# The second attention of a two-layer kernel: new orders of work for its five queues

**Profile.** One profiled execution on the slowest core, in us unless ns is written; L12 is line 12 of the kernel. 1 busy time (PEld: TensorE's weight loads), 2 busy tenths in 40 slices (PEclk: granted clock), 3 DMA queues, 4 the chain that ended last, 5 costly groups with the idle time before them and its releaser, 6 DMA issues. The chain is left out here.

```text
span 1055.0 us, 25389 instructions
## 1 busy us (share of the span) xinstructions
PE 894.6 (85%) x8803; PEld 580.0 (55%) x8803; DVE 784.4 (74%) x1785; ACT 733.9 (70%) x1523; POOL 651.1 (62%) x650
## 2 busy tenths in 40 slices
PE   2779998845799998469999999999999989689986
PEld 1346666632444444116777777677777766544565
DVE  7857886655766667789889898889989976467541
ACT  2257778858855555569999999899999976461132
POOL 4134454433277887359889888888998872211525
PEclk9889999976799999679999999999999998779888
DMA  7402111022000000064555555655555650150250
GB/s 275 99 2 32 19 16 16 1 61 111 9 23 22 22 23 1 1 119 85 90 85 91 82 90 92 91 92 92 91 93 91 92 86 8 39 237 1 73 140 25
DMA packets 177615, 71.66 MB, mean 68 GB/s; under 512 B 156536, under 2 KB 174439, under 8 KB 176686
## 3 DMA queue, kind: packets, MB, share of 16 engines
q1 hardware_dynamic: 176072, 67.49, 32.1%
q0 software_dynamic: 1440, 2.82, 0.7%
HBM read 26.44 MB, written 8.77 MB: 33 GB/s over the span
## 5 line engine op out<-in xcount | busy, mean ns | idle before, releaser
L1883 DVE TENSOR_REDUCE e_neg_max<-e_row_scores 128x1 f32<-128x512 f32 x256 | 167.1, 683 | 32.2 <-PE e_row_scores L1619 31.6
L1561 POOL TENSOR_TENSOR e_p_lo<-e_probs,e_p_hi 128x1024 f16<-128x1024 f32 x64 | 136.1, 2127 | 66.4 <-ACT e_p_hi L1786 37.2
L1786 ACT ACTIVATE e_p_hi<-e_scores 128x512 f16<-128x512 f32 x256 | 145.7, 598 | 1.7 <-PE e_scores L1640 1.5
L406 POOL TENSOR_TENSOR b_p_lo<-b_probs,b_p_hi 128x512 f16<-128x512 f32 x64 | 73.9, 1154 | 96.9 <-ACT b_probs L557 96.0
L1639 PE MATMUL e_scores<-e_q_stack,e_k_stack 128*128 128x256 f16 x512 | 122.5, 273 | 3.2 <-DVE e_p_lo L1890 2.0
L1640 PE MATMUL e_scores<-e_q_high,e_k_high 128*128 128x256 f16 x512 | 122.1, 272 | 0.0
L800 POOL TENSOR_TENSOR c_h_lo<-c_hidden,c_h_hi 128x512 f16<-128x512 f32 x68 | 78.6, 1156 | 52.7 <-ACT c_h_hi L1008 51.4
L1661 PE MATMUL e_mix<-e_v_cols,e_p_hi 128*128 128x65 f16 x1024 | 108.2, 193 | 2.4 <-DVE e_attended L1902 1.4
L1662 PE MATMUL e_mix<-e_v_cols,e_p_hi 128*128 128x64 f16 x1024 | 108.4, 196 | 0.0
L1663 PE MATMUL e_mix<-e_v_cols,e_p_lo 128*128 128x65 f16 x1024 | 107.9, 192 | 0.0
L1619 PE MATMUL e_row_scores<-e_k_high,e_q_high 65*128 65x512 f16 x256 | 87.0, 387 | 20.1 <-DMA e_q_high<-e_q_stack 19.4
(11 more groups left out here) (398 smaller groups left out, 2693.2 us busy)
## 6 DMA issues: line engine op xcount, KB each, us to landing
e_k_high<-e_k_stack SPq DMA_DIRECT2D x64, 128.0 KB
e_q_high<-e_q_stack SPq DMA_DIRECT2D x32, 128.0 KB
w<-in_w SPq DMA_DIRECT2D x2, 2048.0 KB, 10.3
c_w<-in_w SPq DMA_DIRECT2D x17, 192.0 KB, 2.4
placed_scratch<-in_no_rows SPq DMA_DIRECT2D x1, 2313.0 KB, 18.8
a_mask_q<-in_mask_q SPq DMA_DIRECT2D x4, 512.0 KB, 7.9
a_mask_k<-in_mask_k SPq DMA_DIRECT2D x1, 2048.0 KB, 14.0
parts_scratch<-a_parts SPq DMA_DIRECT2D x8, 256.0 KB, 2.3
```

Source lines behind the costliest of these rows:

```text
L1561: nc.gpsimd.tensor_tensor(p_lo[q % 2][1][:], probs[:], p_hi[q % 2][1][:], ALU.subtract).then_inc(lo_done[1], 1)
L1786: act.activation(p_hi[q % 2][head][:, at, :], bank[:], ACT.Exp).then_inc(exp_done, 1)
L1883: dve.tensor_reduce(neg_max[q % 2][:, i % 4:i % 4 + 1], row_scores[n % RBANKS][:], AX.X, ALU.max, negate=True).then_inc(max_done, 1)
```

**Old kernel.**

| what | before |
|---|---|
| median of 3 runs | 1052.38 us (1045.96 to 1055.06) |
| the profiled execution: own time | 1056.8 us |
| its span in the trace | 1055.0 us |
| busy: TensorE, VectorE, ScalarE, GpSimd | 894.6, 784.4, 733.9, 651.1 us |
| mean granted TensorE clock | 0.929 |

**Task.**

```python
def _L1_xattn_ref(x, latents, mask, ln_x_g, ln_x_b, ln_l_g, ln_l_b, qn_g, kn_g, Wq, Wkv, Wout, bout):
    ...
    xn = layernorm(x, ln_x_g, ln_x_b)
    ln = layernorm(latents, ln_l_g, ln_l_b)
    q = (ln @ Wq).reshape(b, m, h, d).transpose(0, 2, 1, 3)
    kv = jnp.concatenate([xn @ Wkv, ln @ Wkv], axis=1)
    kv = kv.reshape(b, n + m, 2, h, d)
    k = kv[:, :, 0].transpose(0, 2, 1, 3)
    v = kv[:, :, 1].transpose(0, 2, 1, 3)
    qn = rmsnorm(q, qn_g) * scale
    kn = rmsnorm(k, kn_g)
    sim = jnp.einsum('bhid,bhjd->bhij', qn, kn)
    ...
    sim = jnp.where(padded_mask[:, None, None, :], sim, max_neg)
    attn = jax.nn.softmax(sim.astype(jnp.float32), axis=-1).astype(sim.dtype)
    out = jnp.einsum('bhij,bhjd->bhid', attn, v)
    out = out.transpose(0, 2, 1, 3).reshape(b, m, h * d)
    return out @ Wout + bout
```

**Change tried.** All event lists of the second attention are replaced: the cycle, the opening, and, new, a closing list for units 14 and 15, whose events are taken out of the cycle. The events, with their instructions and waits, are the same; the lists of SyncE's queue still hold six turns and six copies per unit. Below are the whole cycle, and of the opening and closing lists those for SyncE and (closing) TensorE; the others are reordered in the same way.

```diff
...
 
 CYCLE = {
     "PE": (
-        "r8 k1<< w5> r9 s0 m1 s1 k2<< r10 r11 k3<< w6> s2 w7> m2 q0<< q1<< s3 s4 w0 s5 a2> r12 r13 a3> s6 v0< o0> r14 s7 "
-        "r15 v1< w1 s8 s9 s10 m3 r0< r1< a0 v2< r2< w2 v3< r3< s11 s12 w3 r4< s13 m0< k0<<< r5< r6< s14 a1 s15 w4 r7<"
+        "s0 s1 k0<< r8 w6> r9 a2> r10 m1 s2 w7> s3 r11 r12 a3> k1<< r13 k2<< s4 k3<< s5 s6 m2 r14 r15 q0<< q1<< w0 s7 o0> "
+        "w1 s8 s9 s10 m3 a0 w2 w3 s11 v0< r0< r1< v1< r2< s12 r3< s13 w4 r4< r5< m0< s14 v2< v3< s15 r6< w5 r7< a1"
     ),
     "ACT": (
-        "k1<< f15> m1 h0 h1 f0 k2<< k3<< f1 m2 f2 q0<< h2 q1<< h3 f3 h4 a2> f4 a3> ln0<< ln1<< ln2<< h5 v0< f5 h6 f6 "
-        "hi0<< f7 v1< h7 h8 h9 m3 f8 f9 a0 v2< hi1<< f10 h10 v3< f11 h11 h12 f12 m0< h13 k0<<< f13 h14 h15 a1 f14"
+        "h0 h1 k0<< f0 f1 m1 h2 a2> f2 f3 h3 a3> k1<< k2<< k3<< h4 m2 f4 q0<< h5 h6 f5 q1<< h7 f6 f7 ln0<< ln1<< ln2<< h8 "
+        "h9 m3 f8 h10 f9 f10 a0 h11 v0< f11 hi0<< hi1<< v1< h12 h13 f12 m0< f13 h14 v2< v3< f14 f15 h15 a1"
     ),
     "DVE": (
-        "r8 r9 k1<< n2> r10 r11 L0 k2<< k3<< L1 n3> q0<< gain0<< gain1<< q1<< clamp0<< L2 r12 r13 v0< L3 r14 o0> r15 n0 "
-        "v1< r0< r1< L4 L5 r2< r3< v2< v3< r4< n1 L6 r5< r6< k0<<< r7< L7"
+        "r8 r9 L0 r10 n3> r11 L1 k0<< r12 k1<< r13 k2<< r14 k3<< L2 gain0<< r15 q0<< q1<< L3 clamp0<< gain1<< o0> n0 L4 "
+        "n1 L5 r0< r1< r2< r3< v0< v1< r4< L6 r5< v2< L7 v3< r6< n2 r7<"
     ),
     "POOL": (
-        "low0< hi2< hi3< P2> low1< low2< low3< hi4< P3> norm5< hi5< low4< low5< P0 nw0<< norm0<< norm1<< norm2<< norm3<< "
-        "P1 norm4<<"
+        "low0< hi2< low1< low2< P3> hi3< norm4< low3< hi4< norm5< low4< hi5< low5< P0 P1 nw0<< norm0<< norm1<< norm2<< "
+        "norm3<< P2"
     ),
     "SP": (
-        "turn0< turn1< mask0< m1 turn2< turn3< copy0< copy1< turn4< turn5< m2 copy2< copy3< copy4< copy5< m3 m0<"
+        "turn0< turn1< m1 turn2< turn3< copy0< turn4< turn5< m2 copy1< copy2< copy3< copy4< copy5< mask0< m3 m0<"
     ),
 }
 
 OPENING = {
...
     "SP": (
-        "mask0.0 turn0.0 turn1.0 turn2.0 turn3.0 copy0.0 copy1.0 turn4.0 turn5.0 copy2.0 copy3.0 copy4.0 copy5.0 turn0.1 "
-        "turn1.1 m0.0 copy0.1 copy1.1 turn2.1 turn3.1 m1.0 m2.0 turn4.1 turn5.1 mask0.1 copy2.1 copy3.1 copy4.1 copy5.1 "
+        "turn0.0 turn1.0 turn2.0 turn3.0 copy0.0 turn4.0 turn5.0 copy1.0 copy2.0 copy3.0 copy4.0 copy5.0 mask0.0 mask0.1 "
+        "turn0.1 turn1.1 m0.0 turn2.1 m1.0 turn3.1 copy0.1 turn4.1 copy1.1 turn5.1 copy2.1 copy3.1 copy4.1 m2.0 copy5.1 "
         "m3.0 m0.1"
+    ),
+}
+CLOSING = {
+    "PE": (
+        "s0.14 s1.14 s2.14 r8.14 r9.14 m1.14 a2.13 r10.14 r11.14 r12.14 w6.13 r13.14 w7.13 m2.14 r14.14 s3.14 r15.14 "
+        "a3.13 v0.15 s4.14 s5.14 w0.14 s6.14 o0.13 s7.14 s8.14 w1.14 m3.14 s9.14 s10.14 a0.14 v1.15 v2.15 s11.14 w2.14 "
+        "w3.14 r0.15 r1.15 v3.15 r2.15 s12.14 r3.15 r4.15 r5.15 m0.15 s13.14 s14.14 r6.15 r7.15 w4.14 s15.14 w5.14 s0.15 "
+        "r8.15 a1.14 r9.15 m1.15 s1.15 s2.15 r10.15 r11.15 w6.14 s3.15 w7.14 m2.15 a2.14 r12.15 s4.15 s5.15 r13.15 r14.15 "
+        "s6.15 w0.15 a3.14 r15.15 s7.15 s8.15 m3.15 s9.15 w1.15 s10.15 w2.15 s11.15 s12.15 w3.15 a0.15 s13.15 s14.15 "
+        "w4.15 s15.15 w5.15 o0.14 w6.15 a1.15 a2.15 w7.15 a3.15 o0.15"
+    ),
+    "ACT": (
...
+    "SP": (
+        "turn0.15 turn1.15 turn2.15 copy0.15 m1.14 turn3.15 m2.14 turn4.15 turn5.15 copy1.15 copy2.15 copy3.15 copy4.15 "
+        "copy5.15 mask0.15 m3.14 m0.15 m1.15 m2.15 m3.15"
     ),
 }
 
...
 
 
 
-    first = []
-    for text in OPENING.get(engine, "").split():
-        event, unit = text.split(".")
-        first.append(word(event)[:2] + (int(unit),))
+    def listed(table):
+        events = (text.split(".") for text in table.get(engine, "").split())
+        return [word(event)[:2] + (int(unit),) for event, unit in events]
+
+    first = listed(OPENING)
     cycle = [word(text) for text in CYCLE[engine].split()]
-    out, seen = list(first), set(first)
+    last = listed(CLOSING)
+    out, seen = list(first), set(first + last)
     for turn in range(min(lag for _, _, lag in cycle), UNITS + max(lag for _, _, lag in cycle)):
         for name, i, lag in cycle:
             u = turn - lag
```

More of the change, by code:

```diff
@@ L1273 @@
     "PE": (
[4 rows of a table removed]
[4 rows of a table added]
     ),
     "ACT": (
[5 rows of a table removed]
[5 rows of a table added]
     ),
     "DVE": (
[5 rows of a table removed]
[5 rows of a table added]
     ),
     "POOL": (
-        "nw0.0 bias0.0 bias1.0 bias2.0 bias3.0 nw0.1 norm0.1 norm1.1 norm2.1 low0.1 low1.1 norm3.1 hi2.1 hi3.1 norm4.1 "
-        "low2.1 low3.1 hi4.1 norm5.1 hi5.1 low4.1 low5.1 P0.0 nw0.2 norm0.2 norm1.2 P1.0 norm2.2 norm3.2 norm4.2"
+        "nw0.0 bias0.0 bias1.0 nw0.1 norm0.1 norm1.1 norm2.1 norm3.1 hi2.1 hi3.1 low0.1 low1.1 low2.1 norm4.1 norm5.1 "
+        "hi4.1 low3.1 low4.1 hi5.1 bias2.0 low5.1 bias3.0 P0.0 nw0.2 norm0.2 norm1.2 P1.0 norm2.2 norm3.2 P2.0"
     ),
     "SP": (
-        "mask0.0 turn0.0 turn1.0 turn2.0 turn3.0 copy0.0 copy1.0 turn4.0 turn5.0 copy2.0 copy3.0 copy4.0 copy5.0 turn0.1 "
-        "turn1.1 m0.0 copy0.1 copy1.1 turn2.1 turn3.1 m1.0 m2.0 turn4.1 turn5.1 mask0.1 copy2.1 copy3.1 copy4.1 copy5.1 "
+        "turn0.0 turn1.0 turn2.0 turn3.0 copy0.0 turn4.0 turn5.0 copy1.0 copy2.0 copy3.0 copy4.0 copy5.0 mask0.0 mask0.1 "
+        "turn0.1 turn1.1 m0.0 turn2.1 m1.0 turn3.1 copy0.1 turn4.1 copy1.1 turn5.1 copy2.1 copy3.1 copy4.1 m2.0 copy5.1 "
         "m3.0 m0.1"
+    ),
+}
+CLOSING = {
[7 rows of a table added]
+    ),
+    "ACT": (
[5 rows of a table added]
+    ),
+    "DVE": (
[4 rows of a table added]
+    ),
+    "POOL": (
+        "hi2.15 low0.15 low1.15 norm4.15 hi3.15 low2.15 P3.13 low3.15 hi4.15 norm5.15 low4.15 hi5.15 low5.15 P0.14 P1.14 "
+        "P2.14 P3.14 P0.15 P1.15 P2.15 P3.15"
+    ),
+    "SP": (
+        "turn0.15 turn1.15 turn2.15 copy0.15 m1.14 turn3.15 m2.14 turn4.15 turn5.15 copy1.15 copy2.15 copy3.15 copy4.15 "
+        "copy5.15 mask0.15 m3.14 m0.15 m1.15 m2.15 m3.15"
     ),
@@ L1329, in program @@
             out.append((name, i, u))
-    return out
+    return out + last
 MISC = ("k", "q", "v", "o", "m", "a")
```

**Estimate beforehand.** The prediction took TensorE to set the pace in the second attention, with ScalarE close behind. It summed 11 - 3 + 4 = 12 us off 1052.4, giving 1040 us, between 1030 and 1053.

**Effect.** Run time went down by 1.0%.

| what | before | after |
|---|---|---|
| median of 17 runs each | 1054.25 us (1045.96 to 1063.20) | 1042.58 us (1036.22 to 1047.36) |
| ratio of after to before | | 0.9896, 95% interval 0.9876 to 0.9915 |
| the profiled execution: own time | 1056.8 us | 1039.2 us |
| its span in the trace | 1055.0 us | 1037.4 us |
| busy: TensorE, VectorE, ScalarE, GpSimd | 894.6, 784.4, 733.9, 651.1 us | 894.4, 781.7, 739.2, 649.1 us |

By the ratio the change made the kernel 1.04% faster, 11.0 us, between 9.0 and 13.1 by the interval. The two profiled executions lie 17.6 us apart: that of before took 2.6 us more than its median, that of after 3.4 less.

A forecast was written before the change was run, and what follows sets the result against it.

The forecast's parts named there:

- steady term: Steady units of the second attention: two thirds of TensorE's 16.7 us idle time goes, 11 us, less about 3 taken back.
- closing term: Last two units: mixing them saves 4 us of the 3.3 and 1.7 us waits and the 0.66 clock.
- TensorE sets the pace: Second attention, 480 to 860 us: TensorE busy 363.3 us, idle 16.7, almost all one wait for copies; ScalarE busy 359.7.
- later work ahead of this row score: Steady order: two weighings and a score now precede the first row score, 1.9 us per unit against a 1.4 us wait.
- this place alone carries the gain: Steady units: the work now ahead of the first row score, 1.9 us per unit, alone exceeds the mean copy wait.
- The give-back: Second attention: ScalarE, GpSimd and scores waiting for row maxima take back about 3 us of the 11 saved.
- The opening: First units of the second attention: the new opening order was put at no gain or loss.
- The way to the other side: Scores wait 1.5 us for row maxima in 16 units: 24 us lost, 12 saved, 1064 us; slower by over 1%: 0.08.

**Why the prediction came out right, and where its terms were off.**

The prediction was 1040 us, a gain of 12 us on 1052.4; measured were 1042.6 against 1054.3 in the same runs, a gain of 11.0 us by the ratio (9.0 to 13.1). The main cause of the measured outcome is the reordering of the whole cycle together with the closing list. The cycle takes TensorE's wait for the copies out of the steady units: 15.1 us in 12 waits before, 1.0 in 3 after, from 480 to 850 us. The closing list mixes the last two units. Taken singly, the new cycle (with its opening, without the closing list) gave 8.8 us and the closing list alone 8.4; together 11, as both shorten the same tail. That the total came within 1 us is in part luck: the steady term was somewhat too high, the closing term too low, and a cost of the opening was left out.

That TensorE sets the pace, its idle time nearly all one wait, that of the first row score for the unit's copies: right as to the wait, half right as to the pace. In 350 us of steady units TensorE idled 15.0 us before the change, but ScalarE idled only 16.8. With only the row score moved in the old cycle (in the lists of TensorE and VectorE), TensorE's idle time fell to 8.1 us, ScalarE's only to 14.0, and the unit hardly got shorter; with the whole change they are 3.3 and 4.6. So the unit most likely gets shorter only as far as ScalarE's idle time goes too; no run changed ScalarE's list by itself to show it.

That later work ahead of this row score would cover the wait: right, and shown. With the row score put back in its old place in the new cycle, the wait came back at 2.1 us per unit and the kernel took 1088 us, 3.2% above the one before. Seen from that place, the copies land no sooner than before.

That this place alone carries the gain: this is where the argument was thin. With only this move made in the old cycle, the copy wait vanished, but 0.6 us per unit of waiting for row maxima appeared on TensorE, and the time fell by 0.26% (interval 0.55% less to 0.03% more). In this placement the move alone did not bring the gain; the new cycle, with all five lists, did.

The steady term, 11 us less 3 that other engines take back: about right in sum, wrong in its parts. In three traces with the new cycle twelve steady units took 322.2 to 322.8 us, in three with the old one 326.2 to 330.1; the means differ by 6.2 us. In two of those three old traces some 2.6 us of this are one unit that ran in part at a lower clock. The waiting was read too high: the 18.4 us reach to 880 us and hold the 3.3 us wait of the last units, which the closing term counts again, beside an idle time of 16.7 us read to 860; the steady stretch held 15.1. Of these 14.1 us went, more than the two thirds expected, but only about half of that came out as time: the wait was 1.2 us per unit, and the unit fell by 0.5 to 0.6, to 26.9 us. The give-back, put at 3 us, was about 7. The matmul count in 350 us of steady units rose by 2.1% while TensorE's busy time rose by 3.5%, so part of the wait most likely became short stalls that the busy time hides, with ScalarE now busy 98.7% of that stretch.

The closing term, 4 us from mixing the last two units: mis-sized, and in part laid to the wrong list. The tail from the 13th output addition to the last is 11.8 us shorter in the traces (75.2 to 63.4). With the closing list left out, the new cycle still shortens it by 7.6 us (67.6): the wait of 3.3 us for the copies and the clock of 0.66 from 870 to 880 us, which the forecast gave to the closing list, are gone there already (the wait is 0.9 us, the clock 1.00). By an estimate from these rows the two make 6.7 us, 3.3 of waiting and 3.4 of lost clock (10 us at 0.66). The old cycle with only the row score moved has a tail of 68.4 us and no such fall of the clock either, which fits. The closing list is worth a further 4.2 us in the traces, the size forecast, though only 2.2 by the timed ratios. Alone in the old cycle, it gives nearly all of the shortening (64.9).

The opening, put at nothing: a cost up to the first output addition, of a size at the end that stays open. From the attention's first projection to the first addition the traces with the new opening take 78.5 to 78.9 us, those with the old one 75.3 to 76.8. The new opening alone made the old kernel 0.24% slower (interval 0.03% faster to 0.50% slower), and with the old opening the changed kernel was timed at 0.9845 of the one before, against 0.9896 with the new. But to the last addition the traces of the changed kernel with either opening differ by only 0.7 us.

The way to the other side, scores waiting for row maxima that stand behind the mask rows in the transfer queue: it did not come. Scores waited 0.2 us in all for them from 480 to 880 us.

**What to carry to other kernels.**

A wait that a trace names is rarely worth its length: taking 1.2 us of waiting out of each unit gave 0.5 to 0.6 us of time, and moving only the waiting instruction gave almost nothing. Before counting on such a wait, look at the next engine's idle time: ScalarE was busy 95% here, and kept 14.0 of its 16.8 us of idle time when only the place of the row score changed. Measure a pipelined stage by an event that happens once per unit, not by busy shares, and look at its first and last units by themselves: in the traces the stretch of the last three units gained 11.8 us, the twelve before it 7.2. Parts of one change that act on the same slack do not add up, so time them both alone and left out.

**What the runs showed of the hardware.**

A long wait can cost more than itself. In the kernel before, one steady unit took 30.0 us where its neighbours took 27.4: behind its copy wait of 2.17 us, matmuls of 512 columns started 0.43 us apart. TensorE's timeline there:

```profile
680.37 1.04 PE L1619 MATMUL e_row_scores<-e_k_high,e_q_high 65*128 65x512 f16 x2 [2.17 <-DMA e_q_high<-e_q_stack]
...
681.62 0.64 PE L1580 MATMUL e_misc<-wkv_hi,lat_hi 128*128 128x512 f16 x1
682.05 0.64 PE L1581 MATMUL e_misc<-wkv_hi,lat_lo 128*128 128x512 f16 x1
682.48 0.63 PE L1582 MATMUL e_misc<-wkv_lo,lat_hi 128*128 128x512 f16 x1
```

and the same kind of projection in the changed kernel, 0.22 us apart:

```profile
516.25 0.38 PE L1615 MATMUL e_misc<-wkv_hi,ctx_hi 128*128 128x512 f16 x1
516.47 0.38 PE L1616 MATMUL e_misc<-wkv_hi,ctx_lo 128*128 128x512 f16 x1
516.68 0.38 PE L1617 MATMUL e_misc<-wkv_lo,ctx_hi 128*128 128x512 f16 x1
```

The granted clock of the stretch 680 to 700 us was 0.91 before and 1.00 after, and 512 columns in 0.43 us are 1.2 in a ns, so these matmuls ran at the lower of the two levels, 1.2 GHz, and the others at 2.4. The Trainium skill, TensorE: Matmul & The Clock Gate, Part 1, describes these two rates and gives 426.7 and 215.7 ns from start to start at 512 columns; the trace agrees, with 0.43 and 0.22 us. The run with the old cycle whose longest steady wait was 1.5 us (the closing list alone) shows no such unit: its clock from 510 to 836 us was 1.00 and its twelve steady units took 326.2 us, against 329.9.

Not every long wait did this. In the run with the row score put back in its old place in the new cycle, eleven waits for the copies of 1.5 to 3.0 us stand between 510 and 850 us. Behind seven of them, of 1.74 to 2.60 us, the granted clock of the next 6 us was 0.72; behind the other four, the longest of 2.99 us among them, it was 1.00.

The time of an execution goes with its clock. Of 17 executions of the changed kernel the fastest took 1036.2 us at a mean granted clock of 0.939, the slowest 1047.4 us at 0.925; which of the two drives the other, no run shows.
